# Attention: stack loads issued behind the row maxima's transfer of the same step

**Profiler page.** One profiled execution on the slowest core, in us unless ns is written; L12 is line 12 of the kernel. 1 busy time (PEld: TensorE's weight loads), 2 busy tenths in 40 slices (PEclk: granted clock), 3 DMA queues, 4 the chain that ended last, 5 costly groups with the idle time before them and its releaser, 6 DMA issues. The chain is left out here.

```text
span 3713.5 us, 68083 instructions
## 1 busy us (share of the span) xinstructions
PE 2963.6 (80%) x18456; PEld 2134.6 (57%) x18456; DVE 2288.4 (62%) x6534; ACT 1813.0 (49%) x3390; POOL 1550.7 (42%) x1687
## 2 busy tenths in 40 slices
PE   5888888888876566299999418999999999996575
PEld 3656555565655455199999404555555555555575
DVE  4677777777754344344444456877777777774466
ACT  2555455555543222166666434665665666662154
POOL 5454545454426666388788530011110110113556
PEclk8999999999887777599999758999999999996588
DMA  4655465646524545488888873222232232213432
GB/s 101 112 112 110 92 126 98 125 90 127 91 74 161 176 165 173 128 141 144 142 142 145 200 243 67 69 64 53 62 76 53 58 79 53 58 48 115 152 105 86
DMA packets 297202, 410.13 MB, mean 110 GB/s; under 512 B 37534, under 2 KB 243871, under 8 KB 287648
## 3 DMA queue, kind: packets, MB, share of 16 engines
q1 hardware_dynamic: 238880, 317.43, 35.3%
q0 software_dynamic: 57984, 88.91, 11.9%
HBM read 214.31 MB, written 189.27 MB: 109 GB/s over the span
## 5 line engine op out<-in xcount | busy, mean ns | idle before, releaser
L479 ACT ACTIVATE l_probs<-l_ps_exp 128x512 f32<-128x512 f32 (+1 forms) x1792 | 959.6, 568 | 745.8 <-PE l_ps_exp L353 728.5
L333 PE MATMUL l_ps_max<-l_k_stack,l_q_stack 126*128 126x512 f32 (+3 forms) x2048 | 762.5, 408 | 108.0 <-DVE l_row_max L660 72.5
L663 DVE TENSOR_REDUCE l_row_max<-l_ps_max 128x1 f32<-128x512 f32 x1024 | 683.1, 687 | 247.4 <-PE l_ps_max L333 214.2
L353 PE MATMUL l_ps_exp<-l_q_stack,l_k_stack 128*128 128x512 f32 (+3 forms) x2048 | 710.9, 390 | 56.9 <-DMA l_q_stack<-l_max_parts 41.8
L333 PEld LDWEIGHTS l_ps_max<-l_k_stack,l_q_stack 126*128 126x128 f32 x2048 | 386.5, 199 | 455.2 <-DVE l_row_max L663 261.0
L660 DVE CUSTOM_DVE_ANT_0 l_junk<-l_ps_max,l_causal_mask 128x128 bf16<-128x128 f32 (+3 forms) x1024 | 459.4, 483 | 251.4 <-PE l_ps_max L333 237.0
L353 PEld LDWEIGHTS l_ps_exp<-l_q_stack,l_k_stack 128*128 128x128 f32 x2048 | 405.0, 198 | 266.4 <-ACT l_probs L479 101.5
L377 PE MATMUL l_ps_o<-l_probs,l_v_ones 128*32 128x512 f32 (+3 forms) x4096 | 496.1, 558 | 15.6 <-ACT l_o_raw L471 12.1
L697 POOL TENSOR_SCALAR_AFFINE_SELECT l_probs<-l_probs 128x384 f32<-128x384 f32 (+1 forms) x512 | 204.4, 422 | 408.0 <-ACT l_probs L479 407.6
L724 POOL TENSOR_TENSOR l_x_residual<-l_x_residual,l_b_out 128x1024 f32<-128x1024 f32 x32 | 76.4, 2387 | 678.8 <-DMA l_x_residual<-x 678.8
L1734 POOL DMA_INDIRECT e_sorted_rows<-e_x_rows,e_positions x256 | 266.8, 1042 | 168.2 <-issue 143.2
(11 more groups left out here) (306 smaller groups left out, 6647.1 us busy)
## 6 DMA issues: line engine op xcount, KB each, us to landing
l_q_stack<-l_q_stacked SPq DMA_DIRECT2D x384, 128.0 KB, 3.9
e_x_tile<-e_sorted_rows SPq DMA_DIRECT2D x272, 138.0 KB
l_q_stacked<-l_q_parts SPq DMA_DIRECT2D x32, 1024.0 KB, 5.3
l_k_stack<-l_k_stacked SPq DMA_DIRECT2D x192, 128.0 KB, 6.0
l_x_to_turn<-x SPq DMA_DIRECT2D x32, 512.0 KB, 5.1
l_k_stacked<-l_k_parts SPq DMA_DIRECT2D x16, 1024.0 KB, 4.5
l_x_residual<-x SPq DMA_DIRECT2D x32, 512.0 KB, 4.5
x<-l_y_out SPq DMA_DIRECT2D x32, 512.0 KB, 4.7
```

Of the source, the lines that this page charges most:

```text
L333: mm = pe.matmul(m_ps[:, m_bank(part), col:col + w], qs[0:MAX_ROW, hm, qb * P:(qb + 1) * P], kr, start=True, stop=True)
L353: mm = pe.matmul(e_ps[:, e_bank(s, bk), col:col + w], kr, qs[:, s, q0:S], start=True, stop=True)
L479: act.activation(probs[:, g % 2, j, c * S:c * S + width[c]], e_ps[:, e_bank(s, c), 0:width[c]], ACT.Exp, scale=SCALE).then_inc(e_exped, 1)
L663: ins = dve.tensor_reduce(col, scores, AX.X, ALU.max)
```

**Old kernel.**

| what | value |
| --- | --- |
| median of 3 runs | 3711.09 us (3705.42 to 3715.33) |
| the profiled execution's own time | 3715.23 us |
| its span | 3713.5 us |
| PE busy | 2963.6 us (80%) |
| DVE busy | 2288.4 us (62%) |
| ACT busy | 1813.0 us (49%) |
| q stack loads, causal and not: count, KB, us to landing | 384, 128.0, 3.9 |
| k stack loads: count, KB, us to landing | 192, 128.0, 6.0 |
| q writes: count, KB, us to landing | 32, 1024.0, 5.3 |
| k writes: count, KB, us to landing | 16, 1024.0, 4.5 |

**Computes.**

```python
def _L0_attn_ref(x, w_qkv, b_qkv, w_out, b_out):
    qkv = jnp.einsum('bsi,oi->bso', x, w_qkv) + b_qkv
    qkv = qkv.reshape(B, S, 3, N_HEADS, D_K).transpose(2, 0, 3, 1, 4)
    q, k, v = (qkv[0], qkv[1], qkv[2])
    ...
    q = _rope(q, cos, sin)
    k = _rope(k, cos, sin)
    scores = jnp.einsum('bhqd,bhkd->bhqk', q.astype(jnp.float32), k.astype(jnp.float32)) * scale
    scores = jnp.where(causal, scores, jnp.finfo(jnp.float32).min)
    ex = jnp.exp(scores - jnp.max(scores, axis=-1, keepdims=True))
    attn = ex / (jnp.sum(ex, axis=-1, keepdims=True) + 1e-08)
    o = jnp.einsum('bhqk,bhkd->bhqd', attn, v)
    ...
x = _layernorm(x + _L0_attn_ref(x, ...), axis=-1)
x = _layernorm(x + _L0_ffn_ref(x, ...), axis=-1)
x = _layernorm(x + _L1_attn_ref(x, ...), axis=-1)
x = _layernorm(x + _L1_ffn_ref(x, ...), axis=-1)
```

**Modification.** The loads of a group's stack move from steps 4, 7, 11 and 15 of a batch to steps 5, 9 and 13 and to step 1 of the next batch, each behind the transfer of the maxima of the same step. SyncE's waits for the q and k parts to be written move from step 4 to the place ahead of the first group's loads. The count and the sizes of the transfers stay.

```diff
--- before.py
+++ after.py
@@ -775,24 +775,26 @@
                             if causal:
                                 sp.dma_start(k_dram[bass.ds(b + 1, 1)].rearrange("o r (e i) h t -> (o i h) (r e) t", e=2),
                                              k_parts.rearrange("p r e t -> p (r e) t").bitcast(F32)).then_inc(k_written, DMA)
-                                sp.wait_ge(k_written, (b + 2) * DMA)
                             else:
 
                                 at(sp, e_scored, b * H * NE)
                                 for n, r in enumerate((0, 1, 0)):
                                     sp.dma_start(ks[n * HD:(n + 1) * HD, 1 - par, :].bitcast(F32),
                                                  k_parts[:, r, :].bitcast(F32)).then_inc(ks_landed, DMA)
-                            sp.wait_ge(q_written, (b + 2) * DMA)
-                        if s in (4, 7, 11, 15) and exists(b + 1):
-
-                            gt = (4, 7, 11, 15).index(s)
-                            at(sp, e_scored, (b * H + gt * GH + GH) * NE)
-                            hs = slice(gt * GH, (gt + 1) * GH)
-                            for n, (rq, rk) in enumerate(((0, 0), (0, 1), (1, 0))):
-                                for dram, stack, r in ((q_dram, qs, rq), (k_dram, ks, rk))[:2 if causal else 1]:
-                                    sp.dma_start(stack[n * HD:(n + 1) * HD, hs, :].bitcast(F32),
-                                                 dram[bass.ds(b + 1, 1), r, :, hs, :].rearrange("o d h t -> (o d) h t")
-                                                 ).then_inc(stack_landed[gt], DMA)
+                        if s % GH == MAX_AT:
+                            bt, gt = (b + 1, g - 1) if g else (b, GROUPS - 1)
+                            if exists(bt):
+                                if gt == 0:
+                                    sp.wait_ge(q_written, (bt + 1) * DMA)
+                                    if causal:
+                                        sp.wait_ge(k_written, (bt + 1) * DMA)
+                                at(sp, e_scored, ((bt - 1) * H + gt * GH + GH) * NE)
+                                hs = slice(gt * GH, (gt + 1) * GH)
+                                for n, (rq, rk) in enumerate(((0, 0), (0, 1), (1, 0))):
+                                    for dram, stack, r in ((q_dram, qs, rq), (k_dram, ks, rk))[:2 if causal else 1]:
+                                        sp.dma_start(stack[n * HD:(n + 1) * HD, hs, :].bitcast(F32),
+                                                     dram[bass.ds(bt, 1), r, :, hs, :].rearrange("o d h t -> (o d) h t")
+                                                     ).then_inc(stack_landed[gt], DMA)
                         if s == 5 and exists(b - 1):
                             at(sp, y_evac, (b - 1) * 2)
                             sp.dma_start(xr[:], rows(x_in, b - 1)).then_inc(xr_landed, DMA)
```

**Outcome.** Run time went up by 4.7%.

The changed kernel takes 3886.98 us (median of four runs, 3880.81 to 3890.12), the kernel before in the same comparison 3713.10 us. The ratio is 1.047, with a 95% interval of 1.0449 to 1.0491: 174 us slower, where 39 us faster was forecast.

What follows compares the result with a forecast made beforehand. TensorE was taken to set the pace in the first attention layer, the only one with something to win. Maxima waits 41.8 plus slow stretches 15 less 18 charged gave 39 us saved, so 3672 us, range 3650 to 3702.

Steps and rivals of the forecast that it cites:

- the slower case: First layer: last group's loads delay the q and k writes, first group's loads land 6 us late; about 3744 us, chance 0.08.
- Its sum: First attention layer: 41.8 + 15 - 18 = 39 us saved, so 3672 us.
- The wait for the maxima: First attention layer, TensorE's exponent scores: 15 waits, about 2.8 us each, 41.8 us in all, to vanish nearly whole.
- 18 us charged against it: First layer: 1.2 us per batch lost to the first group's later loads and VectorE's lost slack, 18 us in all.
- the 15 us: First layer: TensorE's slow stretch after each maxima wait should go too, estimated at 1 us per batch from doubled scores.
- Second layer: The second attention layer: the change has nothing to win there, so it should not move.

**Why the prediction was wrong.**

**What the change cost.** The changed kernel is slower mainly because the last group's loads are issued in step 1 of the next batch, behind a 512 KB x load and a 1 MB q write, 5.3 us before TensorE asks for them at step 5. TensorE then stood about 7 us per batch, and its waits for the k stack grew from 4.9 to 167.1 us. With these loads alone put back at step 15 the ratio to the kernel before fell from 1.047 to 1.0109 (1.0074 to 1.0144), so they make up about 134 of 174 us; with them alone moved the kernel took 3778.54 us against 3700.71.

**Step that failed first: the last group's loads.** The prediction placed them ahead of the x load and the q write, as the cause of late writes and a wait at step 9, and kept that for the slower case. In the diff they stand below both, so they are the ones that come late, at step 5. Its sum therefore had no term for them. Nor was the time from issue to need looked at. In the trace of the kernel before, SyncE starts the last group's loads at 385.14, and the sixth of the first group's loads at 411.69, 2.3 us after the first of them:

```profile
385.14 0.32 SPq L793 DMA_DIRECT2D l_q_stack<-l_q_stacked  x1
...
411.69 0.37 SPq L793 DMA_DIRECT2D l_k_stack<-l_k_stacked  x1
```

TensorE's row scores of step 5, the first to want the last group, start at 406.34:

```profile
406.34 0.40 PE L333 MATMUL l_ps_max<-l_k_stack,l_q_stack 126*128 126x128 f32 x2
```

So these loads had 21 us, and the change cut this to 5.3. What six loads need could be estimated from the same trace: 2.3 us until the sixth is issued and 6.0 us until a k stack load lands, in the middle case, so 8.3 us. In the changed kernel the last group's six took 12.5 us from the first issue to TensorE's start. Issued ahead of the two transfers they took 8.6, and the kernel still lost 2.2%: the order cost about 94 us and the late step about 40.

**Right in mechanism, wrong in worth: the maxima.** The wait for the maxima was forecast to vanish, and it fell from 41.8 to 0.4 us. It was counted as a gain with 18 us charged against it for the first group's later loads and for VectorE. The charge was too small. With the first group and the waits for the writes moved alone the maxima no longer held TensorE, the k stack held it for 44.8 us in all instead of 4.9, and the time was the same (ratio 0.9993, 0.9977 to 1.0009). The six loads left at 415.31 and TensorE asked for them at 421.56, 6.2 us later; they needed about 8.8 us. Before, they left at 409.35 and were wanted at 422.88, 13.5 us later; the prediction took 3 us off at either end, which leaves 7.5, but did not set the time that the six loads need against it. The charge of 1.2 us per batch stands against waits of 2.1 to 2.7 us in most batches. Nor did the 15 us come back that were to come from the clock: TensorE was busy for 2969.9 us with this move, against 2963.6 before.

**Missed: the third group.** Moving its loads from step 11 to step 13 costs about 30 us alone (ratio 1.0082), about half of it through ScalarE's longer stop at the turn of the loop: TensorE waited for the copy of o for 22.4 us instead of 5.9. The prediction did not look there.

**Clock.** The prediction saw that TensorE runs slowly after a wait and booked it as a gain only. The same 18456 matmuls took 2963.6 us before and 3004.5 after, a loss of about 41 us: after a 7 us stop the granted clock was 0.50 to 0.52 (1.2 GHz), and TensorE worked at it for about 4 us. The length of that stop is not the whole of it. With the last group's loads moved alone the stops at step 5 were nearly as long (most of them 5 to 7.4 us), in the place of those for the maxima, and the matmuls took 2967.6 us. In the full change each batch has the stop at step 5 and another of about 2.3 us at step 9; how the 41 us divide between them is not shown.

**Slower case.** It was priced at 3744 us by a wait of 6 us at step 9. The waits came at two places, about 7 us per batch at step 5 and 2.3 at step 9, and the one at step 9 stayed at about that length with the last group's loads put back and the k write landing in 4.7 us again. So it was the first group's own later start, and not late writes, that made it.

**Second layer.** It was forecast not to move, and that held: its start moved from 2207 to 2376 us, 169 of the 174.9 us between the spans. From its first to its last row maximum it took 1097.7 us against 1090.3, and in the traces of the other runs 1084 to 1100.

In the queue, the Trainium skill's page "DMA: Bandwidth & Descriptors", section "Queues, rings and completion order", states that on each DMA engine descriptors are consumed in ring order. The trace agrees as far as it goes: the same six loads came 3.9 us sooner once they were issued ahead of the x load and the q write. About 1.9 us of this is the issuing itself, which took SyncE 4.6 us behind the two transfers and 2.7 us ahead of them.

**What to carry to other kernels.**

When a transfer is moved behind another, write down for every moved transfer the time from its new issue to the first use, read from the timeline, and hold it against the time that the whole bunch needs to land, with the bytes issued just ahead of it counted in. A load that was early enough is not late by one or two steps but by where its deadline lies: here the first and the last group had no room for their moves (TensorE stood about 2.5 and 7 us for them), while in the middle of the layer TensorE hardly stood for the two others. And freeing the small urgent transfer was worth nothing here, as the bulky one that had been ahead of it is wanted one step later.

**What the runs showed that was not expected.**

ScalarE stops at each turn of the loop over two batches, and how long it stops differed with the loads issued just before: about 3 us before the change (14.5 over five turns), and over 6 us with the third group's loads issued at step 13 instead of 11 (31.9 over five). In the 10 us around one such stop of the run with that move alone, the transfer queues were (packets, MB, share of the time of the 16 DMA engines):

```profile
q1 hardware_dynamic: 292, 1.20, 100.3%
q14 instruction: 2, 0.02, 1.4%
```

So instruction packets travel on the same engines while loads and the y store fill them. The Trainium skill's page "Runtime: NRT & Kernel Launch", section "Instruction fetch mechanics", says that a taken branch out of the pages at hand has to fetch its target by DMA before execution goes on. The length of the stop under load agrees with that, but no run here separates the fetch from other causes, so it remains the likely reading and not a shown one.

SyncE itself was held as well: the issues of two loads took 1.62 and 0.94 us in the changed kernel, where the other four took 0.3 to 0.4, with the x load and the q write just ahead of it.
